# Exponent mask in a strided order, and the last tile's rounding and weight subtraction on VectorE

## The edit

The exponent mask on VectorE writes and reads its 128 x 512 tiles in the order of the place within a block, then the block, so that successive elements are 32 apart. For tile 15, the last, GpSimd's part in the rounding and the subtraction that forms `WN` are done by VectorE, in buffers of their own (`H`, free by then); its mask stays contiguous. The feed-forward sum of tile 13 is issued ahead of tile 15's rounding instead of one step later.

```diff
--- before.py
+++ after.py
@@ -21,6 +21,7 @@
 EPS = 1e-5
 ROWS = NB * L
 PAIRS = ROWS // P
+LAST = PAIRS - 1
 HC = ROWS // 2
 SEQ = HC // L
 N = 512
@@ -879,7 +880,7 @@
 
             def chosen(n):
 
-                if here(n):
+                if here(n) and n < LAST:
                     pool.wait_ge(s_mr, n + 1)
                     if n >= 1:
                         pool.wait_ge(s_wt, n)
@@ -1052,7 +1053,8 @@
 
             def magic(which, count):
                 dve.wait_ge(s_scaled[which], count)
-                do(ts(MB.bitcast(I32), VB.bitcast(I32), 0x7F800000, None, ALU.bitwise_and))
+                do(ts(MB.bitcast(I32).rearrange("p (b k) -> p k b", k=BLK), VB.bitcast(I32).rearrange("p (b k) -> p k b", k=BLK),
+                      0x7F800000, None, ALU.bitwise_and))
                 ts(MB, MB, 0.25, MAGIC, ALU.max, ALU.mult).then_inc(s_magic[which], 1)
 
             def seqs(ap):
@@ -1161,8 +1163,32 @@
 
             def rounding(n):
 
-                if here(n):
+                if here(n) and n < LAST:
                     magic(1, n + 1)
+
+            def last_chosen(n):
+
+                if n == LAST:
+                    dve.wait_ge(s_mr, n + 1)
+                    dve.wait_ge(s_wt, n)
+                    tt(WN, G, REST, ALU.subtract).then_inc(s_wn, 1)
+
+            def last_quantized(n):
+
+                if n == LAST:
+                    vb, mb = H[:, 0:N], H[:, N:2 * N]
+                    top, inverse = (qs[:, (2 * (n % 2) + k) * NBLK:(2 * (n % 2) + k + 1) * NBLK] for k in range(2))
+                    dve.wait_ge(s_amax[1], n + 1)
+                    do(tt(inverse.bitcast(I32), ends[:, :], top.bitcast(I32), ALU.subtract))
+                    do(tt(blocks(vb), blocks(row(n)), inverse.unsqueeze(2).broadcast_to([P, NBLK, BLK]), ALU.mult))
+                    do(ts(mb.bitcast(I32), vb.bitcast(I32), 0x7F800000, None, ALU.bitwise_and))
+                    ch(ts(mb, mb, 0.25, MAGIC, ALU.max, ALU.mult))
+                    do(ts(vb, vb, 1.5, -1.5, ALU.min, ALU.max))
+                    do(tt(vb, vb, mb, ALU.add))
+                    do(tt(vb, vb, mb, ALU.subtract))
+                    dve.wait_ge(s_qt[1], n)
+                    tt(blocks(xq[:, :]), blocks(vb), top.unsqueeze(2).broadcast_to([P, NBLK, BLK]), ALU.mult
+                       ).then_inc(s_qd[1], 1)
 
             def last_norm(s, rs):
 
@@ -1221,11 +1247,16 @@
             for m in range(SLOTS + 1):
                 slot(m)
             for t in range(PAIRS + 11):
-                fed(t - 10)
+                if t != LAST + 8:
+                    fed(t - 10)
                 attended(t)
                 weight_products(t - 6)
                 block_scales(t - 7)
+                if t == LAST + 7:
+                    fed(LAST - 2)
+                last_quantized(t - 7)
                 without_largest(t - 5)
+                last_chosen(t - 5)
                 largest(t - 4)
                 if t == 6:
                     last_norm(1, RS_LAST)
```

## The computation

```python
# cross-attention: the largest topk of the correlation become weights
w, idx = jax.lax.top_k(corr.transpose(0, 1, 3, 2), topk)
w = jax.nn.softmax(w, axis=-1)
...
def quantize_mxfp4(t):
    tb = t.reshape(shp[:-1] + (shp[-1] // BLOCK_SIZE, BLOCK_SIZE))
    amax = jnp.max(jnp.abs(tb), axis=-1, keepdims=True)
    scale = jnp.exp2(jnp.floor(jnp.log2(amax)) - E2M1_EMAX)
    v = tb / scale
    e = jnp.clip(jnp.floor(jnp.log2(jnp.maximum(jnp.abs(v), 2.0 ** (-10)))), 0.0, E2M1_EMAX)
    step = jnp.exp2(e - 1.0)
    q = jnp.clip(jnp.round(jnp.abs(v) / step) * step, 0.0, E2M1_MAX) * jnp.sign(v)
    return (q * scale).reshape(shp)
...
x = _layernorm(x + _L0_attn_ref(x, ...), axis=-1)
x = _layernorm(x + _L0_xattn_ref(x, ctx_4096, ctx_4096), axis=-1)
out = jnp.einsum('bsk,nk->bsn', quantize_mxfp4(x), quantize_mxfp4(weight)) + bias
x = _layernorm(x + out, axis=-1)
```

## Baseline

| what | value |
|---|---|
| time, median of 3 runs | 324.37 us (323.95 to 324.76) |
| profiled execution | 324.38 us, span 322.2 us |
| busy: TensorE, VectorE, ScalarE, GpSimd | 269.6, 266.8, 239.5, 184.4 us |
| chain that ended last | GpSimd 35%, TensorE 21%, issue 13%, VectorE 13%, ScalarE 13% |
| GpSimd by tenths, slices 21 to 40 of 40 | 99989999999999997792 |
| granted TensorE clock, slices 37 to 40 | 6, 9, 5, 5 tenths |
| exponent mask, line 1055 | 20 times, 839 ns in the mean; 419 shortest, 1469 longest |
| magic product, line 1056 | 20 times, 427 ns the median |
| VectorE product with a PSUM operand, line 1151 | 48 times, 681 ns in the mean |

### Its profile

How to read it: one execution, slowest core, us unless ns; L and a number is a source line. 1 busy time by engine, 2 the same in 40 slices (tenths; PEclk the granted TensorE clock), 3 DMA queues, 4 the chain that set the end, 5 groups by cost and what they waited for, 6 DMA issues and landing times.

```text
span 322.2 us, 4490 instructions
## 1 busy us (share of the span) xinstructions
PE 269.6 (84%) x1088; PEld 110.6 (34%) x1096; DVE 266.8 (83%) x864; ACT 239.5 (74%) x556; POOL 184.4 (57%) x233
## 2 busy tenths in 40 slices
PE   1597788988989887898999999999989899769443
PEld 1223222322323232254543555534544434413110
DVE  5979989889889894458999999999999999876530
ACT  6056789889899798967767789888889785665524
POOL 1027422203204204023399989999999999997792
PEclk9999999999999999999999999999999999996955
DMA  6999999502114002500000000000000010000003
GB/s 208 395 263 341 344 164 219 141 2 63 39 29 132 31 0 40 92 2 1 2 0 1 2 0 2 33 35 35 3 33 34 33 35 34 1 33 35 33 34 130
DMA packets 14415, 24.56 MB, mean 76 GB/s; under 512 B 2611, under 2 KB 3251, under 8 KB 14390
## 3 DMA queue, kind: packets, MB, share of 16 engines
q1 hardware_dynamic: 12310, 20.09, 18.5%
q0 software_dynamic: 2080, 4.19, 7.6%
HBM read 15.89 MB, written 4.19 MB: 62 GB/s over the span
## 4 chain that ended last, share of the span: by engine, by line
POOL 35%; PE 21%; issue 13%; DVE 13%; ACT 13%; DMA 3%; SPq 1%; POOLq 0%; DVEq 0%; ACTq 0%
POOL big L893 5%; POOL big L886 5%; POOL big L899 5%; POOL xq L795 4%; POOL big L877 3%; POOL big L790 3%; POOL X L909 3%; DMA big<-in_xT_dram 3%; ACT L720 2%; PE ps L361 2%; POOL big L892 2%; PE ps L535 2%; PE ps L450 2%; PE ps L476 2%; PE ps L422 2%
## 5 line engine op out<-in xcount | busy, mean ns | idle before, releaser
L1074 DVE SCALAR_TENSOR_TENSOR X<-ps,X 128x512 f32<-128x512 f32 x48 | 31.2, 684 | 15.6 <-PE ps L504 6.6
L621 ACT ACTIVATE big<-X,lnv 128x512 f32<-128x512 f32 x48 | 34.3, 714 | 11.8 <-DVE X L1074 11.7
L372 PE MATMUL ps<-ctx_ring,consts 64*128 64x512 f32 (+1 forms) x96 | 34.9, 633 | 0.0
L422 PEld LDWEIGHTS ps<-consts,big 96*128 96x128 f32 x256 | 30.7, 192 | 6.6 <-DVE big L1109 2.7
L1151 DVE TENSOR_TENSOR big<-ps,ctxf 128x512 f32<-128x512 f32 x48 | 30.4, 681 | 1.9 <-PE ps L458 1.2
L422 PE MATMUL ps<-consts,big 96*128 96x64 f32 x256 | 30.9, 274 | 1.2 <-DVE big L1109 1.1
L649 ACT ACTIVATE X<-X,lnv 128x512 f32<-128x512 f32 x32 | 25.9, 809 | 0.6
L806 POOL TENSOR_TENSOR big<-big 128x512 f32<-128x512 f32 x4 | 5.8, 1443 | 35.4 <-DVE big L1187 25.2
L1139 DVE MATCH_REPLACE8 big<-w,big 128x64 f32<-128x64 f32 x128 | 25.1, 209 | 0.0
L886 POOL TENSOR_TENSOR big<-big 128x512 f32<-128x512 f32 x16 | 20.3, 1267 | 6.5 <-DVE big L1139 6.0
L790 POOL TENSOR_TENSOR big<-X,qs 128x512 f32<-128x512 f32 x20 | 20.9, 1048 | 1.6
(11 more groups left out here) (172 smaller groups left out, 664.5 us busy)
## 6 DMA issues: line engine op xcount, KB each, us to landing
big<-in_xT_dram SPq DMA_DIRECT2D x4, 1024.0 KB, 9.4
ctx_ring<-in_ctx_dram SPq DMA_DIRECT2D x16, 256.0 KB, 4.9
out_dram<-X SPq DMA_DIRECT2D x16, 256.0 KB, 2.0
X<-in_x_dram SPq DMA_DIRECT2D x2, 1536.0 KB, 11.6
X<-rows_sb POOLq DMA_DIRECT2D x1, 3072.0 KB, 21.6
X<-in_wq_dram SPq DMA_DIRECT2D x1, 1024.0 KB, 5.9
X<-in_x_dram SPq DMA_DIRECT2D x2, 512.0 KB, 4.1
X<-rows_sb POOLq DMA_DIRECT2D x1, 1024.0 KB, 8.7
```

Of the source, the lines that this page charges most:

```text
L372: mm(bank(LANE_BANK[lane]), mat((CY_0, CY_1, CY_C)[f])[half, :], ctx_ring[half, r * N:(r + 1) * N], start=True, stop=True).then_inc(s_cfor ...
L422: last = mm(ps[:, 2 * N + j * P + b * L:2 * N + j * P + (b + 1) * L], PQ[0:EVEN, b * N + j * P:b * N + (j + 1) * P], mat(IC_E)[0:EVEN, 0:L ...
L621: squared[k, n] = chain(a(JUNK[k], row(n), ACT.Square, bias=st[:, 0:1], scale=-float(V), accum_out=st[:, 2:3]))
L1074: stt(row(m), bank(b), 0.0, row(m), ALU.add, ALU.add, accum_out=st[:, 0:1]).then_inc(s_sum[k], 1)
```

## On the chip

The edit saved 0.69% of the run time.

The changed kernel took 322.5 us, the median of 5 runs (321.8 to 323.92), against 324.5 us before (323.95 to 324.94): ratio 0.9931, interval 0.9907 to 0.9955. It is faster beyond the noise, by 2.0 us where 4.8 were forecast to come off. The profiled execution took 323.92 us, the slowest of the five, and the kernel before was profiled at 324.38 us, so the two traces lie only 0.5 us apart where the medians lie 2.0 us apart.

The account below looks back on a forecast made before the run. GpSimd was taken as the bound of the steady part, about 9.85 us a tile. The terms -1.9 + 0.5 - 1.1 - 2.3 summed to -4.8 us, giving 319.5 us, range 316.8 to 322.0.

Parts of the forecast that it names:

- The strided mask was to take GpSimd's stretches away: Steady tiles: one of GpSimd's two lengthened operations shrinks, 0.18 us over some 10 tiles, -1.9 us.
- That GpSimd is the bound: Steady part: GpSimd takes about 9.85 us a tile, nearly back to back, and leads the last-ending chain with 35%.
- The strongest way to the other side: Steady tiles: mask costs 1.35 us regardless, VectorE becomes the bound, about 0.5 us more a tile over ten: 325.5 us.
- The first stage's masks: First stage: four masks go from 0.42 to 0.7 us on an often busy engine, +0.5 us.
- The rounding on VectorE: Tail, block scales' end to last multiplication's end: 5.3 us on VectorE instead of 7.6, -2.3 us.
- The subtraction of the last tile on VectorE: End: last weight subtraction starts at 288.2, so TensorE's transposes start about 289.4 instead of 290.55, -1.1 us.
- if the clock stays up: End: the earlier transposes might gain more than 1.1 us if the clock stays up; no size given.

Follow-up runs that it names:

- the last tile's work alone: The whole change with the mask back in contiguous order, against the kernel before: 320.83 us, ratio 0.9865 (0.9807 to 0.9922).

## Afterwards

### Why the prediction was wrong

The forecast was 319.5 us, from 316.8 to 322.0, and the time was 322.5. It was faster, as forecast, but by 2.0 us instead of 4.8. One step failed in its mechanism, and another gave more than was counted and hid part of that.

**The strided mask was to take GpSimd's stretches away (-1.9 us). This step failed, and it is the main cause of the small gain: the mask costs time.** With the strided mask alone the kernel took 328.65 us against 325.51, 2.9 us more by its ratio; with the mask contiguous again and all else of the change kept, 320.83 us, 4.4 us less by its ratio. What was missed is that the order of the elements doesn't take the mask out of GpSimd's way. It only makes it longer: 0.61 us alone instead of 0.42. Beside GpSimd it still waits until the 1.26 us subtraction there, the one that forms `WN`, is done, and then keeps GpSimd's next operation, a small subtraction that can take 0.28 us, from running for 0.2 us longer than the contiguous one did: 0.67 us instead of 0.47. GpSimd works nearly back to back in the steady part, so a tile grew from 9.85 to 10.06 us, 2.4 us from tile 0 to tile 13. The forecast had read the stretches rightly as shutting out, and then took the freedom of the strided form (0.7 us whatever GpSimd does) from nothing in the profile. It also gave the swelling from 0.42 to 1.35 us to both VectorE operations; in a steady tile only the mask swells, and the magic product keeps its 0.43 us. The Trainium skill, "SBUF — State Buffer", section "Who interferes with whom", says that the two engines share a pair of ports that one of them holds for a whole instruction, and that `tensor_scalar` takes it in its two-port modes; the trace agrees, with 0.42 us becoming 1.35 beside GpSimd. "VectorE: DVE Perf Modes" of the Trainium skill, section "Mode 2×_2P — use both read ports for one tensor", ties that mode to operands in SBUF and an even outermost dimension; the strided view's outermost dimension is 32, and the trace agrees in that the mask is still shut out, 1.54 us beside GpSimd. A mask in a form that does not wait for GpSimd was not run.

**That GpSimd is the bound held for most of the steady part.** The strongest way to the other side was that VectorE, with hardly any idle time, becomes the bound. (Its price was put at 325.5 us; its own terms, 324.4 + 5 - 1.1 - 2.3, give 326.0.) Four more operations on VectorE in each tile, 0.6 us, left the time at 326.0 us against 325.51, ratio 1.0007, and from tile 5 to tile 13 a tile took 9.87 us instead of 9.85. VectorE's slack hides inside the mask, which counts as busy while it waits: it shrank from 1.35 to 0.96 us. In the first five tiles, where a tile takes 9.6 us in the mean, the same work cost 1.3 us, so there VectorE has less slack. With the mask left out altogether GpSimd's normalisation fell from 0.96 to 0.77 us, a tile from 9.85 to 9.71 (9.66 in the last ones), and the kernel took 322.25 us against 325.8. So most of the 0.18 us a tile that was forecast is there to be had where VectorE enters once less, but the reordering enters as often as before, and for longer.

**The first stage's masks (+0.5 us) cost nothing.** The changed kernel's first scaling of weights starts 0.37 us later (31.60 against 31.23), before any mask has run, and the last tile of weights is written back 0.37 us later (124.66 against 124.29). Four longer masks in between added nothing; they are off that stage's critical path.

**The rounding on VectorE (-2.3 us) held.** From the end of the last tile's block scales to the end of its last multiplication it took 5.5 us instead of 7.6, and with the rounding and the moved sum alone, without the strided mask and with the subtraction on GpSimd, the kernel took 323.44 us against 325.51: 2.1 us. Two of its operations met a normalisation on GpSimd and took 0.99 and 1.06 us where 0.7 was counted; less waiting between the others than counted made up most of that.

**The subtraction of the last tile on VectorE (-1.1 us) was mis-sized, and luckily so.** Put beside the rounding, it brought the time from 323.44 to 320.83 us, 2.3 us by the ratios, though their intervals overlap. The transposes started 1.4 us sooner behind the rounding's first step on GpSimd for tile 13, its scaling (0.93 us instead of 2.32), and tile 14's scaling followed after 8.84 us instead of 10.97. In the 5 us that start 5 us after tile 13's scaling, TensorE's granted clock was 1.00 with the subtraction on VectorE and 0.77 without. The forecast had allowed for more "if the clock stays up", without a price; how much of the other 1.2 us is the clock's wasn't measured. In the profiled execution of the whole change the clock had fallen to 0.66 just before, and the transposes started 1.89 us after that scaling, so that trace holds less of this gain.

So the forecast summed -1.9 for the steady masks, +0.5 for the first stage's, -1.1 for the subtraction and -2.3 for the rounding. In the same order it came out, by the ratios of the parts, as +2.9 (which holds the strided masks of the whole kernel), 0, -2.3 and -2.1: -1.5 us, where the whole change measured -2.0, within the intervals.

### What to carry to other kernels

An operation that takes several times its shortest length beside another engine is waiting, and what it costs that engine is its own length once it gets in. Making it gentler in its access pattern but longer is then the wrong way: shorten it, leave it out, or move it to where the other engine is idle, and read the other engine's next operation to see what it costs. Busy time that is really waiting is slack, which a few harmless extra operations in front of it measure at once; look at the length of a tile in each part of the kernel then, and not only at the total time.

### What the runs showed of the hardware

A `tensor_scalar` of 128 x 512 four-byte elements with successive elements 32 apart took 0.61 us (605 ns at its shortest), where the contiguous one took 0.42 (419 ns). The Trainium skill, "Vector Engine (DVE) Microarchitecture Reference", section 5.2, says that a port runs at full rate only over runs of at least two adjacent words; the trace agrees in direction.

Products and sums on VectorE with both operands in SBUF stretched beside GpSimd as well, and stretched it. In the kernel with the last tile's work alone, the timeline of the last rounding, 305 to 310 us:

```profile
305.01 0.99 DVE L1182 TENSOR_TENSOR H<-X,qs 128x512 f32<-128x512 f32 x1
...
306.56 1.25 POOL L910 TENSOR_SCALAR X<-X,lnv 128x512 f32<-128x512 f32 x1 [1.10 <-ACT lnv L631]
...
307.30 1.06 DVE L1186 TENSOR_TENSOR H<-H 128x512 f32<-128x512 f32 x1
308.39 0.69 DVE L1187 TENSOR_TENSOR H<-H 128x512 f32<-128x512 f32 x1
```

The normalisation is 1.25 us long where it can be 0.77, and the VectorE sum beside it 1.06 where the next one, alone, is 0.69. In the same kernel the last tile's subtraction on VectorE made GpSimd's scaling 1.59 us long instead of 1.05, and that kernel was the fastest of all the same. The Trainium skill, "SBUF — State Buffer", section "Who interferes with whom", names this case: an operation with two inputs in SBUF contends with a GpSimd operation that reads SBUF.
